# Attention with a ternary-weight product: two row buffers, held-back loads and reordered tails at a batch's end

### What does this kernel compute?

```python
def layer(x):                               # x: (16, 4096, 1024) float32
    Q, K, V = x @ W1 + b1, x @ W2 + b2, x @ W3 + b3
    attn = softmax(Q @ K.T / sqrt(1024))
    x = layernorm(x + (attn @ V) @ W4 + b4)
    w_scale = mean(abs(weight)) + 1e-8
    wq = clip(round(weight / w_scale), -1, 1)
    a_scale = max(abs(x), axis=-1) + 1e-8
    aq = round(clip(x / a_scale * 127, -128, 127))
    y = (aq @ wq.T) * (w_scale * a_scale / 127)
    return layernorm(x + y)
```

### What does the change do?

- The quantised rows of the two tiles of a pair go to two buffers: `aqb` for t = 0, and `junk` for t = 1, which was only written as the discarded output of `row_term`.
- The reload of A moves from ScalarE's queue, after the last pair's second `probs`, to GpSimd's, behind the landing of the last transpose of probabilities of the batch; the load of the next batch's first x tile follows it, and the other tiles follow one another behind that.
- VectorE adds the last pair's output O itself (`add_last`) where GpSimd did.
- `proj_q` can do a part of its eight blocks; the first two are split into four pieces that stand between the last `ffn` groups.
- In the second pass over the keys (`hf` 1) the first block of scores of pair 2 comes after the attention product of pair 0, not before it. The orders of VectorE, ScalarE, the loads and SyncE are changed at the first pairs and in the tail. Two of the eight roundings of the second weight (`w_quant`) move ahead of the first pass.

The diff, cut: the renaming of `xa_po` to `x_add`, the orders of the first two pairs on VectorE, and those of the first pass's loads are left out.

```diff
         r6b = [rt[:, 0, :], rt[:, 1, :]]
         r67 = [rt[:, 2, :], rt[:, 3, :]]
+        AQ = (aqb, junk)
         BKA, BKB, BKC = (0, 4), (1, 3), (2, 5)
...
             e.wait_ge(fold_ev, 8)
             e.wait_ge(fodd_ev, 8)
 
-            def proj_q(b, k):
+            def proj_q(b, k, lo=0, hi=8):
                 X = XC[SEQ[b][k]]
-                if k == 0 and b > 0:
+                if k == 0 and b > 0 and lo == 0:
                     e.wait_ge(a_ld, 16)
                     e.wait_ge(f_ev, 2 * NP * b - 4)
                 e.wait_ge(x_ld[k], 16 * (b + 1))
-                for fb in range(8):
+                for fb in range(lo, hi):
                     n = b * NQP + k * 8 + fb
                     if n >= 4:
                         e.wait_ge(q_ev, n - 3)
...
                             e.wait_ge(s_ev, 2 * (2 * G + t - 1) + j // 2 + 1)
-                        if (t == 0 and p > 2 or t == 1 and p == 2) and j == 2:
+                        if j == 2 and p >= 2 and t == (1 if ph % 2 == 0 and p == 2 else 0):
                             e.wait_ge(o_dv, 5 * (G - 2) + 4)
                     for c in range(8):
                         mm = e.matmul(ps[:, j, :],
...
                 product(5, R2, TV2, True, False)
-                if E_ % NP == 0:
+                if E_ % NP == 0 and ph % 2 == 0:
                     e.wait_ge(s_ev, 4 * E_ + 10)
                 elif E_ % NP == NP - 1:
...
                     proj_v7(ph, 1)
                     G0 = ph * NP
                     for G in range(G0, G0 + NP):
-                        if G != G0 + 2:
+                        if G != G0 + 2 or hf == 1:
                             scores(G, 0)
                         if hf == 1 and G >= G0 + 3:
                             ffn(G - 3, 0)
                         scores(G, 1)
                         if hf == 1 and G >= G0 + 3:
                             ffn(G - 3, 1)
-                        if G == G0 + 1:
+                        if G == G0 + 1 and hf == 0:
                             scores(G0 + 2, 0)
                         if G > G0:
                             attend(G - 1)
                     ffn(L - 2, 0)
                     ffn(L - 2, 1)
                     attend(L)
+                    ffn(L - 1, 0)
                     if b + 1 < B:
-                        proj_q(b + 1, 0)
-                    ffn(L - 1, 0)
+                        proj_q(b + 1, 0, 0, 4)
                     ffn(L - 1, 1)
+                    if b + 1 < B:
+                        proj_q(b + 1, 0, 4, 8)
                     ffn(L, 0)
+                    if b + 1 < B:
+                        proj_q(b + 1, 1, 0, 4)
                     ffn(L, 1)
                     if b + 1 < B:
-                        proj_q(b + 1, 1)
+                        proj_q(b + 1, 1, 4, 8)
 
 
         def vector(e):
...
+            def add_last(E_, t):
+                I = 2 * h1_index(E_) + t
+                X = XR[E_ % 3]
+                e.wait_ge(x_add, I)
+                e.wait_ge(xr_po, I + 1)
+                e.wait_ge(o_dv, 5 * E_ + 5)
+                e.wait_ge(o_ac, 2 * E_ + 2)
+                e.tensor_tensor(out=X[:, t, :], in0=X[:, t, :], in1=O[:, t, :],
+                                op=ADD).then_inc(x_add, 1)
+
             am_at = {}
 
...
                 e.wait_ge(v_step, steps[0])
-                if I > 0:
-                    J = I - 1
-                    e.wait_ge(aqt_ld[J % 2], 16 * (J // 2 + 1))
-                e.tensor_scalar(out=aqb[:], in0=zq[:], scalar1=-C1,
+                if I > 1:
+                    e.wait_ge(aqt_ld[t], 16 * (I // 2))
+                if I == 1:
+                    e.wait_ge(rt_dv, 2 * NP)
+                e.tensor_scalar(out=AQ[t][:], in0=zq[:], scalar1=-C1,
                                 scalar2=-128.0, op0=ADD,
                                 op1=MAXO).then_inc(aq_dv, 1)
 
...
+                            scores_out(G, 0, 0)
+                            norm1(G - 2, 0)
+                            scores_out(G, 0, 1)
+                            neg_max(G, 0)
+                            p_sums(G - 1)
+                            a_scale(G - 2, 0)
                             scores_out(G, 1, 0)
-                            norm1(G - 2, 0)
-                            p_sums(G - 1)
                             scores_out(G, 1, 1)
                             neg_max(G, 1)
                             norm1(G - 2, 1)
-                            a_scale(G - 2, 0)
-                            for k in range(3):
-                                attend_out(G - 1, k)
+                            attend_out(G - 1, 0)
                             quant(G - 2, 0)
+                            attend_out(G - 1, 1)
+                            attend_out(G - 1, 2)
+                            a_scale(G - 2, 1)
                             attend_out(G - 1, 3)
-                            a_scale(G - 2, 1)
                             attend_out(G - 1, 4)
                             quant(G - 2, 1)
                         else:
                             norm1(G - 2, 0)
                             scores_out(G, 0, 1)
                             neg_max(G, 0)
+                            if p == 3:
+                                ffn_out(G - 3, 0)
                             p_sums(G - 1)
                             a_scale(G - 2, 0)
-                            ffn_out(G - 3, 0)
+                            if p > 3:
+                                ffn_out(G - 3, 0)
                             norm2(G - 3, 0)
                             scores_out(G, 1, 0)
                             norm1(G - 2, 1)
...
                         for k in range(5):
                             attend_out(L, k)
                         continue
+                    ffn_out(L - 2, 0)
+                    norm1(L - 1, 0)
                     p_sums(L)
-                    ffn_out(L - 2, 0)
+                    a_scale(L - 1, 0)
                     attend_out(L, 0)
-                    norm1(L - 1, 0)
+                    norm1(L - 1, 1)
                     attend_out(L, 1)
+                    quant(L - 1, 0)
+                    attend_out(L, 2)
                     ffn_out(L - 2, 1)
-                    attend_out(L, 2)
-                    a_scale(L - 1, 0)
                     attend_out(L, 3)
-                    norm1(L - 1, 1)
+                    a_scale(L - 1, 1)
                     attend_out(L, 4)
-                    quant(L - 1, 0)
+                    add_last(L, 0)
+                    quant(L - 1, 1)
+                    norm1(L, 0)
+                    add_last(L, 1)
+                    norm1(L, 1)
                     norm2(L - 2, 0)
-                    a_scale(L - 1, 1)
-                    norm1(L, 0)
-                    quant(L - 1, 1)
+                    ffn_out(L - 1, 0)
+                    a_scale(L, 0)
                     norm2(L - 2, 1)
-                    a_scale(L, 0)
-                    norm1(L, 1)
-                    ffn_out(L - 1, 0)
                     quant(L, 0)
+                    ffn_out(L - 1, 1)
                     a_scale(L, 1)
-                    ffn_out(L - 1, 1)
+                    norm2(L - 1, 0)
                     quant(L, 1)
-                    norm2(L - 1, 0)
                     norm2(L - 1, 1)
+                    ffn_out(L, 0)
+                    norm2(L, 0)
                     if b + 1 < B:
                         a_sums(b + 1, 0)
                         a_sums(b + 1, 1)
                         a_sums(b + 1, 2)
-                    ffn_out(L, 0)
-                    norm2(L, 0)
                     ffn_out(L, 1)
                     norm2(L, 1)
 
...
-                            if hf == 1:
-                                scale_o1(G - 1, 0)
-                                scale_o1(G - 1, 1)
+                            attend_out(G - 1, 1)
                             row_sums(G + 1, 0)
                             probs(G + 1, 0)
+                        elif p == 1:
+                            row_sums(G, 0)
+                            probs(G, 0)
+                            row_sums(G, 1)
+                            attend_out(G - 1, 0)
+                            probs(G, 1)
+                            scale_o1(G - 1, 0)
+                            scale_o1(G - 1, 1)
                             attend_out(G - 1, 1)
                         elif hf == 0:
                             if p > 2:
                             attend_out(G - 1, 1)
                         elif p == 2:
                             norm1(G - 2, 0)
+                            row_sums(G, 0)
+                            probs(G, 0)
+                            scale_z(G - 2, 0)
                             attend_out(G - 1, 0)
                             row_sums(G, 1)
+                            norm1(G - 2, 1)
                             probs(G, 1)
-                            norm1(G - 2, 1)
-                            scale_z(G - 2, 0)
```

(130 more changed lines are left out.)

6 lines of the change are left out of this document (1 added, 5 removed).

### What did one profiled run look like?

One profiled execution on the slowest core, in us unless ns is written; L12 is line 12 of the kernel. 1 busy time (PEld: TensorE's weight loads), 2 busy tenths in 40 slices (PEclk: granted clock), 3 DMA queues, 4 the chain that ended last, 5 costly groups with the idle time before them and its releaser, 6 DMA issues.

```text
span 2585.1 us, 36949 instructions; the slowest of 8 cores (2534.4 to 2585.1 us)
## 1 busy us (share of the span) xinstructions
PE 2408.3 (93%) x10954; PEld 1070.7 (41%) x10954; DVE 1626.7 (63%) x2838; ACT 1207.5 (47%) x1867; POOL 682.3 (26%) x522
## 2 busy tenths in 40 slices
PE   7799899999898899899878999999999999999996
PEld 3344344444343343344323444444444444444442
DVE  2546755555456677678756656555553678887777
ACT  1132434343235576567633234343432467776765
POOL 2000323332104333233320013333220233333332
PEclk9999999999999999999988999999999999999998
DMA  9963777867526867876698427767772576667763
GB/s 168 216 193 116 157 175 177 191 175 198 158 50 122 129 153 145 137 155 158 136 162 189 162 62 179 200 167 200 162 179 92 110 143 164 163 153 143 140 153 114
DMA packets 446243, 397.23 MB, mean 154 GB/s; under 512 B 346080, under 2 KB 380896, under 8 KB 443488
## 3 DMA queue, kind: packets, MB, share of 16 engines
q1 hardware_dynamic: 377200, 191.43, 36.4%
q0 software_dynamic: 68704, 201.35, 31.1%
q10 hardware_dynamic: 144, 2.10, 0.3%
HBM read 206.06 MB, written 130.02 MB: 130 GB/s over the span
## 4 chain that ended last, share of the span: by engine, by line
PE 63%; DVE 13%; DMA 11%; issue 6%; SPq 2%; ACT 2%; POOL 1%; another core or an unknown queue 1%; DVEq 0%; ACTq 0%; POOLq 0%
PE ps L481 24%; PE ps L512 19%; DMA aqT<-aqb 6%; PE ps L309 5%; PE ps L393 4%; PE ps L502 4%; PE ps L406 4%; DMA PT<-Pb 4%; DVE scor L867 2%; SPq L1729 2%; PE ps L295 2%; DVE xr L988 1%; DVE stats L953 1%; PE ps L563 1%; DVE zq L971 1%
## 5 line engine op out<-in xcount | busy, mean ns | idle before, releaser
L481 PE MATMUL ps<-xc,qtt 128*128 128x512 bf16 x4096 | 913.9, 383 | 42.1 <-DVE O L931 26.2
L481 PEld LDWEIGHTS ps<-xc,qtt 128*128 128x128 bf16 x4096 | 402.8, 99 | 539.2 <-issue 67.7
L1284 ACT ACTIVATE Pb<-scor,stats 128x2048 bf16<-128x2048 f32 x128 | 256.6, 2004 | 520.8 <-DVE stats L892 424.5
L867 DVE TENSOR_SCALAR_CACHE_REDUCE scor<-ps 128x1024 f32<-128x1024 f32 x256 | 310.7, 1222 | 172.6 <-PE ps L481 172.2
L502 PE MATMUL ps<-wqT,aqT 128*128 128x512 fp8e4 x1024 | 247.3, 398 | 53.5 <-DMA aqT<-aqb 42.0
L512 PE MATMUL ps<-VTm,PS 128*128 128x512 bf16 x1024 | 239.5, 388 | 24.7 <-DVE PS L909 23.0
L1306 ACT ACTIVATE Pb<-scor,stats 128x2048 bf16<-128x2048 f32 x128 | 256.6, 2005 | 11.8
L1550 POOL TENSOR_TENSOR xs<-xs,bob 128x1024 f32<-128x1024 f32 x64 | 150.4, 2351 | 373.2 <-DVE junk L876 373.2
L512 PE MATMUL ps<-VP,PT 128*128 128x512 bf16 x1024 | 241.9, 379 | 6.1 <-ACT O L1318 6.0
L1570 POOL TENSOR_TENSOR xr<-xr,O 128x1024 f32<-128x1024 f32 x64 | 149.8, 2357 | 326.1 <-DVE O L935 321.9
L512 PE MATMUL ps<-VP,PS 128*128 128x512 bf16 x1024 | 232.2, 379 | 2.4 <-DVE O L918 1.1
(11 more groups left out here) (170 smaller groups left out, 2884.6 us busy)
## 6 DMA issues: line engine op xcount, KB each, us to landing
qtt<-qts POOLq DMA_DIRECT2D x64, 512.0 KB, 7.9
xs<-xt POOLq DMA_DIRECT2D x64, 512.0 KB, 5.8
xbo<-xs POOLq DMA_DIRECT2D x64, 512.0 KB, 4.6
o1h<-O SPq DMA_DIRECT2D x32, 1024.0 KB, 5.7
xs<-xbo POOLq DMA_DIRECT2D x64, 512.0 KB, 5.4
xr<-o1h POOLq DMA_DIRECT2D x32, 1024.0 KB, 5.9
out<-xr SPq DMA_DIRECT2D x64, 512.0 KB, 3.5
qts<-VP SPq DMA_DIRECT2D x32, 512.0 KB, 7.0
```

What stands on the lines that cost most here:

```text
L481: mm = e.matmul(ps[:, j, :], qtt[(G + 1) % 2][:, c, t * 128:(t + 1) * 128], XC[j][:, c, :], start=(c == 0), stop=(c == 7))
L867: e.tensor_scalar(out=scor[:, t, jp * 1024:(jp + 1) * 1024], in0=ps[:, 2 * jp:2 * jp + 2, :], scalar1=1.0, scalar2=NEG_BIG, op0=MUL, op1=MAXO,
L1284: e.activation(out=Pb[:, t, :], in_=scor[:, t, :], func=AF.Exp, scale=INV32, bias=col(smx(t, 4)), accum_out=col(smx(t, 5))).then_inc(e1_ac, 1)
```

### How fast was the old version?

| | us |
|---|---|
| time, median of 3 runs | 2592.31 |
| the profiled execution | 2586.62, span 2585.1 on the slowest core |
| spans of the 8 cores | 2534.4 to 2585.1 |
| TensorE busy | 2408.3 (93%) |
| VectorE, ScalarE, GpSimd busy | 1626.7, 1207.5, 682.3 |
| reload of A, from issue to landing | 22.6 |
| loads of x into the first four tiles, median to landing | 54.0 (8 issues) |
| transposes of rows `aqT<-aqb`, median to landing | 5.2 (longest 19.2) |

### Did it help?

The edit saved 4.7% of the run time.

The kernel became faster: the ratio of its time to the time before is 0.953, with a 95% interval from 0.943 to 0.963. Its profiled execution took 2472.56 us, with a span of 2471.0 us on the slowest core, where the one before took 2586.62 and 2585.1.

A forecast was written before the change was run, and what follows sets the result against it. The prediction took TensorE's waits for transposed rows in the tails as what the change acts on hardest; 24 + 7 - 6 = 25 us from 2592 gave near 2566 us, range 2542 to 2590.

The forecast's parts named there:

- The wait for O at L931 stays: TensorE's wait for VectorE's addition to the output O: claimed unchanged by the change, so given no gain in the sum.
- The first batch's tail: a net 24 us: End of the first batch: shorter waits for the second product's left operand and less half clock, minus later loads; 24 us gained.
- The first two waits: First batch's tail, beside two slow transposes of probabilities: holding back A and x should remove about 16 of 18 us.
- The two later waits: First batch's tail, from single row buffer and serial normalise-to-transpose chain: two buffers and VectorE's rearranged work remove 9 of 13 us.
- The late x: End of the first batch's tail: A and x start later, so the next projection may wait 5 us for them.
- The last tail: 6 us and 1 or 2 more: Last tail, same chain without the loads: 6 us gained there, 1 or 2 more after the last product.
- Starts of the second passes: 6 us lost: Start of each query pass over the second key half: one score block fewer before the first attention product; 6 us charged in all.
- its way to the other side: Slower case: late A and x stall the projection 25 us and slow the last row transposes, passes pay 7 us each; 2604 us.

### Why was the prediction wrong: the largest gain lay in the even stretch that it took as fixed?

The forecast was 25 us less, near 2566 us, with a range of 2542 to 2590 (its terms, 24 + 7 - 6, give 2567). The kernel became about 4.7% faster, 2472.56 us in the profiled execution, where the kernel before took 2586.62.

The main cause of the measured gain, about half of it, is the place of one load. In the second passes the next pair's queries were loaded the moment their buffer came free, which was also the moment when the pair's transposes were issued; a row's transpose took 6.4 us in the median beside a query load and 3.4 without (second batch). With that single statement put back in the changed kernel it took 2523 to 2536 us, 51 to 63 us more, and the body of the first batch's second pass (from its third to its fifteenth attention product) grew from 393.7 to 421.0 us on the mean of four cores, while the batch's tail stayed (158.2 and 158.4 us). The rest comes from other loads moved out of the transposes' way, in the first batch's tail and at the ends of the first passes, and from the new orders. The parts overlap, and neither kind brings the whole: with all the loads moved and nothing else the kernel was 2.4% faster, with everything but the loads 1.3%. On the mean core these two were worth 35 and 51 us of the 97.

- **"The wait for O at L931 stays."** L931 is VectorE's addition of an attention product to the output O. This step failed, and it was the costly one. TensorE waited 26.2 us in 11 places for that output; the wait is gone, and the two bodies became 20.9 and 8.8 us shorter on the mean core, half clock behind the waits included. The forecast took the change for one of tails and pass starts, and did not ask what VectorE was doing when O was late: it stood at the rounding of a row, waiting 29.2 us in the first body (mean of the cores) for the row transpose before. The diff moved the query load in every pair.
- **Which part removes it.** The forecast had the second buffer as the help against slow row transposes. With one buffer again the changed kernel took 2467 us, no more than with two; with two buffers alone the kernel before took 2588 us, and its bodies took 413.5 and 412.6 us, with VectorE waiting for the transposes of probabilities in place of those of rows. A second buffer only moved the wait along the same slow queue.
- **The first batch's tail: a net 24 us.** Measured 22.0 us (180.2 to 158.2). The size was right by luck, as the shares were not. Moving the loads alone gives 17.6 us, everything but the loads 17.8, and both together only 22.0: they remove the same waits. The first two waits were to lose 16 of 18 us; on the mean core they went from 19.1 to 9.2, since what is left is a wait for the tail's first row transpose, and the reload of A and the first x, held behind the transposes of probabilities, now run beside it (the rows are below). The two later waits were to lose 9 of 13 us and went from 14.6 to 3.9. The late x was charged at 5 us: on the mean core TensorE waits 6.3 us in the projection that ends the tail, where it waited for nothing before. The second buffer is worth 1.7 us here.
- **The last tail: 6 us and 1 or 2 more.** Measured 0.8. The tail has no load of A or x in its way in either kernel, and its chain of normalise, scale, round and transpose is serial with two buffers too; see the rows below. Of the 10.7 us that the forecast gave to this tail 10.0 stood there, 0.64 in the first batch's.
- **Starts of the second passes: 6 us lost.** The sign was wrong: they gained 7.5 and 4.2 us. The 23.0 us of waits for the sums of probabilities were placed by guess at the passes' starts; the timeline shows that the two longest, 5.99 and 7.86 us, stood at the last attention product of the first passes, and those went with the loads (15.9 us for that stretch in place of 21.8 and 20.2). The other two, 5.55 and 3.55, stood at the second attention product of the second passes, none at the first. At the starts the sums came early enough for the attention product to go first. The block of scores taken away from before it costs a wait of 1.4 us for the sums, not 7.
- **The first pairs of the first passes** were in no term. They gained 9.4 and 7.0 us; with the loads alone moved the first of them stayed at 60.3 us (60.2 before), with everything but the loads it was 53.4, so it is mostly the new orders of VectorE and ScalarE. Which of their moves does it was not tried.

The rows of the last tail, timeline of TensorE after the change (start, duration, idle before):

```profile
2428.76 3.61 PE L503 MATMUL ps<-wqT,aqT 128*128 128x512 fp8e4 x16
2438.26 6.57 PE L503 MATMUL ps<-wqT,aqT 128*128 128x512 fp8e4 x16 [5.89 <-DMA aqT<-junk]
2452.47 9.75 PE L503 MATMUL ps<-wqT,aqT 128*128 128x512 fp8e4 x32 [7.64 <-DMA aqT<-aqb]
```

The same waits as before in other places: 13.5 us here, 14.0 us before (9.33, 0.64 and 4.03). And the first batch's tail, same core, timeline of TensorE with the issues of A, of x and of the first row transpose from the timeline of all engines ahead of it:

```profile
1232.85 0.55 POOL L1679 DMA_DIRECT2D A<-abh  x1
1233.38 0.91 POOL L1529 DMA_DIRECT2D xc<-xf  x1
1239.81 1.44 SPq L1746 DMA_TRANSPOSE aqT<-aqb  x1
```

```profile
1241.28 1.89 PE L513 MATMUL ps<-VTm,PT 128*128 128x512 bf16 x8
1253.85 6.56 PE L503 MATMUL ps<-wqT,aqT 128*128 128x512 fp8e4 x16 [10.68 <-DMA aqT<-aqb]
1260.25 7.07 PE L296 MATMUL ps<-xc,A 128*128 128x512 bf16 x32
1267.15 3.62 PE L503 MATMUL ps<-wqT,aqT 128*128 128x512 fp8e4 x16
...
1281.04 4.93 PE L503 MATMUL ps<-wqT,aqT 128*128 128x512 fp8e4 x16 [3.36 <-DMA aqT<-aqb]
...
1293.92 3.61 PE L503 MATMUL ps<-wqT,aqT 128*128 128x512 fp8e4 x16 [1.04 <-DMA aqT<-junk]
```

Four waits of 31.4 us before the change have become three of 15.1 us. The longest that is left, 10.68 us, is for the transpose issued at 1239.81, which took 13.8 us to land beside the reload of A (2 MB) and x (1 MB); over the cores it took 10.0 to 13.8 us, against 3.9 to 5.0 for the same one before. So the late place of these two loads has a price, which the forecast had only in its way to the other side and not in its sum.

### What carries over to other kernels?

When an engine waits for a transfer, look at what else was issued in the same microsecond, and ask of each whether it has to go then: a prefetch that is needed 20 us later can wait until the urgent transfers have landed. A second buffer hides a slow transfer only if nothing else that is needed waits in the same queue; here VectorE met the delay at the next transfers. And a wait that a view sums over the span has to be found in the timeline before a change is charged or credited with it.

### What did the runs show of the hardware?

A transposing transfer can take twice as long when one more ordinary load is in flight. In the body of the second batch's second pass a row transpose of 256 KB beside the two 512 KB loads of `xs` took 3.6 us in the median, and 6.4 us with a 512 KB query load besides, with a longest of 15.3 us; without any of the three it took 3.3. The query load took 7.0 us in the median (15.3 at most) beside transposes and 4.9 (6.1 at most) without. Whether it is the third load's bytes or the way its data lie was not tried. The transposes are issued by SyncE and the load by GpSimd, so the two had separate queues and still slowed each other. By the Trainium skill, "DMA: Bandwidth & Descriptors", section "Issuing engines are not separate DMA queues", transfers started by different engines run on the same 16 DMA engines and interleave there; the traces agree, with the 6.4 us against 3.6.

In the first passes the same overlap is still there after the change (three transposes of probabilities beside each query load, 5.9 us against 4.3 in the median), and costs almost nothing: on seven of the eight cores TensorE waits 0.6 us in the 311.6 us of each of these bodies, on the eighth 2.1 us in the first. No rounded rows stand in the queue there; that this is the reason was not tried.

A wait of a few us also cost clock. Four groups of 16 matmuls of the kernel before, first batch's second pass, timeline of TensorE with the idle time before each:

```profile
860.84 5.30 PE L481 MATMUL ps<-xc,qtt 128*128 128x512 bf16 x16 [3.23 <-DVE O L931]
900.46 6.47 PE L481 MATMUL ps<-xc,qtt 128*128 128x512 bf16 x16 [4.54 <-DVE O L931]
...
1006.85 3.61 PE L481 MATMUL ps<-xc,qtt 128*128 128x512 bf16 x16 [2.55 <-DVE O L931]
...
1083.04 5.30 PE L481 MATMUL ps<-xc,qtt 128*128 128x512 bf16 x16 [2.28 <-DVE O L931]
```

After 3.23 and 4.54 us of waiting the group took 1.7 and 2.9 us longer than the 3.61 of an undisturbed one; after 2.55 us it did not, after 2.28 us it did. The granted clock over the four groups was 0.68, 0.55, 1.00 and 0.68: a part of the longer ones ran at 1.2 in place of 2.4 GHz. In that body the waits came to 14.3 us on the mean core and the time beyond the 393.7 us of the changed kernel to 20.9.
